# Last G of a CIN kernel in two parts and two banks, with other quads for ScalarE in tiles 6 and 7

### What does this kernel compute?

```python
def _cin_forward(x, weights, biases):        # x: (512, 39, 16) f32
    x0 = xk = x
    for idx, s in enumerate([128, 128, 128]):
        w = weights[idx].reshape(39, fk, s)  # fk: 39, then 128, 128
        out = einsum('bid,bjd,ijs->bsd', x0, xk, w) + biases[idx][None, :, None]
        outs.append(out); xk = out
    return sum(concatenate(outs[1:], axis=1), axis=-1)      # (512, 256)
```

### What was edited?

Tile 6 goes from four V quads to five, with k = 1, 3, 6, 8, 9 in place of 1, 5, 6, 8. Tile 7 keeps five, at k = 2, 4, 6, 8, 9 in place of 1, 3, 6, 8, 9. The fold of tile 6 moves from step 71 to step 73 and its G product from step 76 to step 77. The last G is made by two matmuls, of 13 and of 27 of the 40 column groups, into two banks (`bankg` and `banks[0]`); VectorE copies the first and ScalarE the second. The split was 9 and 31, in one bank, both copied by VectorE. The bias product of `y2_half(1)` is issued ahead of the last G.

```diff
-    "SVSSSVVSVS",
     "SVSVSSVSVV",
+    "SSVSVSVSVV",
-G_LAST = [(0, F // 4), (F // 4, GC)]
+G_LAST = [(0, F // 3), (F // 3, GC)]
-FOLD_STEP = [19, 26, 33, 42, 52, 64, 71]
-INTO_G_STEP = [25, 32, 39, 50, 62, 69, 76]
+FOLD_STEP = [19, 26, 33, 42, 52, 64, 73]
+INTO_G_STEP = [25, 32, 39, 50, 62, 69, 77]
+        bankl = [bankg, banks[0]]
...
+        def last_g(n):
+            lo, hi = G_LAST[n]
+            return bankl[n][:, 0:BT * (hi - lo)]
+        def last_g_home(n):
+            lo, hi = G_LAST[n]
+            return gs[:, lo:hi, BC - BT:BC], last_g(n).rearrange("p (i b) -> p i b", b=BT)
...
-            sp.wait_ge(s_gs, NT - 1)
-            sp.wait_ge(s_gl, len(G_LAST))
+            sp.wait_ge(s_gs, NT)
             sp.dma_start(y1, gs[:, F, :]).then_inc(s_out, 16)
...
             for n in range(2):
+                if n:
+                    act.wait_ge(s_g, NT + 1)
+                    nc.scalar.activation(*last_g_home(1), ACT.Copy).then_inc(s_gs, 1)
                 act.wait_ge(s_y, n + 1)
...
             dve.wait_ge(s_g, NT)
-            for lo, hi in G_LAST:
-                nc.vector.tensor_copy(gs[:, lo:hi, BC - BT:BC], g_bank(NT - 1)[:, lo:hi, :]).then_inc(s_gl, 1)
+            nc.vector.tensor_copy(*last_g_home(0)).then_inc(s_gl, 1)
...
+            def last_into_g():
+                pe.wait_ge(s_f, NT)
+                pe.wait_ge(s_gs, NT - 1)
+                for n, (lo, hi) in enumerate(G_LAST):
+                    nc.tensor.matmul(last_g(n), h1[:, :], xblk[:, NT - 1, BT * lo:BT * hi],
+                                     start=True, stop=True).then_inc(s_g, 1)
+            def y2_bias(n):
+                nc.tensor.matmul(banky[n][0:HB, 0:S], times_d[:, 0:HB], b2r[:, :], start=True, stop=False)
             def y2_half(n):
-                nc.tensor.matmul(banky[n][0:HB, 0:S], times_d[:, 0:HB], b2r[:, :], start=True, stop=False)
                 for i in range(F):
-                    for m, (first, _) in enumerate(G_LAST):
-                        if n and i == first:
-                            pe.wait_ge(s_gl, m + 1)
+                    if n and i == G_LAST[0][0]:
+                        pe.wait_ge(s_gl, 1)
+                    if n and i == G_LAST[1][0]:
+                        pe.wait_ge(s_gs, NT)
...
+            y2_bias(0)
             y2_half(0)
-            into_g(NT - 1)
-            pe.wait_ge(s_gs, NT - 1)
+            pe.wait_ge(s_v, QI * (len(V_AT) - RING + 1))
+            y2_bias(1)
+            last_into_g()
             y2_half(1)
```

More of the change, by code:

```diff
@@ L263, in build @@
         s_gs = sem("g_copied")
-        s_gl = sem("last_g_parts_copied")
+        s_gl = sem("last_g_first_part_copied")
         s_y = sem("y2_half_ready")
```

### What did one profiled run look like?

The page is one execution under the profiler, slowest core; times in us unless marked ns, Lnnn a source line. Parts: engine busy times, 40 slices in busy tenths (PEclk is TensorE's granted clock), DMA queues, the critical chain, the costliest instruction groups (busy, mean ns, idle before and its releaser), DMA issues.

```text
span 93.5 us, 1732 instructions; the slowest of 8 cores (91.9 to 93.5 us)
## 1 busy us (share of the span) xinstructions
PE 84.6 (91%) x506; PEld 65.6 (70%) x506; DVE 71.8 (77%) x187; ACT 61.8 (66%) x212; POOL 59.9 (64%) x59
## 2 busy tenths in 40 slices
PE   6989869499997999799999999999999999999860
PEld 2279648287864688488788888878887888867550
DVE  0148598699999943999999719999799963999532
ACT  2611551999719699658569937969987999960120
POOL 6007080894974999998964999990884795383000
PEclk9999999999888999999999999999999999999999
DMA  3899999999956999970000000000000000000010
GB/s 35 278 211 314 304 292 319 327 362 340 312 196 206 231 254 334 314 249 23 4 0 0 7 0 0 0 0 0 7 0 0 0 0 0 7 0 0 0 28 7
DMA packets 4829, 11.59 MB, mean 124 GB/s; under 512 B 827, under 2 KB 1444, under 8 KB 4820
## 3 DMA queue, kind: packets, MB, share of 16 engines
q1 hardware_dynamic: 4532, 10.96, 38.8%
q10 hardware_dynamic: 288, 0.52, 1.8%
HBM read 11.42 MB, written 0.07 MB: 123 GB/s over the span
## 4 chain that ended last, share of the span: by engine, by line
PE 41%; DVE 15%; ACT 11%; DMA 10%; POOL 7%; issue 6%; SPq 5%; POOLq 0%; DVEq 0%
DMA wf<-in_w 10%; ACT prod L499 7%; DVE slots L613 6%; POOL slots L668 6%; PE banks L678 5%; PE banks L681 5%; PE banks L677 5%; PE bankh L702 5%; PE bankv L677 5%; PE bankv L681 4%; PE bankv L678 4%; PE bankg L717 4%; ACT wh L457 3%; PE bankv L727 3%; DVE wl L333 3%
## 5 line engine op out<-in xcount | busy, mean ns | idle before, releaser
L499 ACT ACTIVATE prod<-banks,xc 128x128 f32<-128x128 f32 x180 | 49.8, 402 | 8.5 <-PE banks L681 7.9
L668 POOL TENSOR_TENSOR slots<-slots,prod 128x512 f32<-128x512 f32 x23 | 30.5, 1331 | 5.0 <-ACT prod L499 3.2
L613 DVE SCALAR_TENSOR_TENSOR slots<-bankv,xc,slots 128x128 f32<-128x128 f32 x100 | 27.1, 339 | 0.4 <-PE bankv L681 0.4
L677 PE MATMUL banks<-wh,h0h 128*128 128x512 f32 (+1 forms) x47 | 21.5, 458 | 0.7 <-ACT h0h L442 0.3
L681 PE MATMUL banks<-wh,h0l 128*128 128x512 f32 (+1 forms) x47 | 18.2, 388 | 0.0
L678 PE MATMUL banks<-wl,h0h 128*128 128x512 f32 (+1 forms) x47 | 18.1, 386 | 0.0
L664 POOL TENSOR_TENSOR slots<-prod 128x512 f32<-128x512 f32 x8 | 10.5, 1310 | 8.8 <-ACT prod L499 8.8
L555 DVE TENSOR_REDUCE h<-slots 128x128 f32<-128x1024 f32 x6 | 12.0, 1999 | 5.3 <-POOL slots L668 5.3
L677 PE MATMUL bankv<-wh,h0h 128*128 128x512 f32 x33 | 14.8, 449 | 1.4 <-POOL wl L333 0.8
L702 PE MATMUL bankh<-z,w0s 128*128 128x256 f32 (+2 forms) x50 | 14.1, 365 | 1.5 <-DVE z L367 1.4
L681 PE MATMUL bankv<-wh,h0l 128*128 128x512 f32 x33 | 13.0, 395 | 0.0
(11 more groups left out here) (64 smaller groups left out, 87.5 us busy)
## 6 DMA issues: line engine op xcount, KB each, us to landing
wf<-in_w SPq DMA_DIRECT2D x4, 512.0 KB, 10.3
w2s<-in_w SPq DMA_DIRECT2D x4, 512.0 KB, 10.4
x<-in_xz SPq DMA_DIRECT2D x3, 512.0 KB, 10.4
xblk<-in_xblocks SPq DMA_DIRECT2D x4, 320.0 KB, 13.5
x<-in_xz SPq DMA_DIRECT2D x3, 384.0 KB, 11.3
x<-in_xz SPq DMA_DIRECT2D x3, 256.0 KB, 12.1
prod<-in_w0pq ACTq DMA_DIRECT2D x2, 256.0 KB, 4.7
w2s<-in_w SPq DMA_DIRECT2D x1, 448.0 KB, 7.6
```

Source lines behind the costliest of these rows:

```text
L499: a = nc.scalar.activation(to[:, lane], banks[S_AT[t, k] % RING][:, lane], ACT.Copy, scale=xc[:, t, i:i + 1])
L613: nc.vector.scalar_tensor_tensor(out=part, in0=bankv[v % RING][:, m * S:(m + 1) * S], scalar=xc[:, t, i:i + 1], in1=part if n else seed, o ...
L668: nc.gpsimd.tensor_tensor(sums, sums, second, ALU.add).then_inc(s_q, 1)
L677: nc.tensor.matmul(o, ah, bh, start=start, stop=False)
```

### How fast was the old version?

| what | value |
|---|---|
| median of 3 runs | 94.97 us (94.28 to 94.98) |
| the profiled execution: its time, its span | 95.27 us, 93.5 us |
| spans of the 8 cores | 91.9 to 93.5 us |
| granted TensorE clock, last 40% of the span | full |
| TensorE busy | 91% of the span |
| VectorE, ScalarE, GpSimd busy | 77%, 66%, 64% |
| TensorE busy, 62.0 to 83.5 us | all of it |
| VectorE busy, 74 to 77 us, 77 to 80 us | 2.32 us, 1.35 us |
| ScalarE's copy of one whole G (128x320), at 83.28 us | 0.46 us |
| four y2 copies and adds behind the last matmul, to their end | from 90.44 us to 91.66 us |

### Did it help?

Change in run time: +0.45%.

The changed kernel takes 95.62 us (median of 20 runs) where the kernel before takes 95.14 us (20 runs): ratio 1.0045, 95% interval 1.0027 to 1.0064. It is slower, by 0.27 to 0.64%, some 0.4 us; 94.3 us was forecast, 0.7 us less than before.

The account below looks back on a forecast made before the run. TensorE never rests up to the last quad, near 83.6 us as before; only the tail chain moves. Last G 0.35 us earlier plus 0.35 us from it to the second y2 half: 0.7 off 94.97, 94.3 us, range 93.8 to 94.9.

Parts of the forecast that it names:

- VectorE's work from tile 7's first quad to the last fold: VectorE near the end: first quad at about 78.1 us, tile 6's fold to 80.7, four quads to 84.9, last fold about 86.35.
- The forecast of the last fold: Tail: last fold ends at about 86.35 us against 86.83; last G starts near 86.5 instead of 86.87, about 0.35 us gained.
- the four quads between: VectorE between tile 6's fold and the last fold: four quads from 80.7 to 84.9 us.
- The wait for GpSimd: Before tile 6's fold, VectorE idles 2.26 us for GpSimd's last sum; this goes, while one more VectorE quad costs 1.05 us.
- The tail: From last G's start to second y2 half: 1.14 us falls to about 0.8 with 104 columns first, 0.35 us gained.
- ScalarE's copy of the other 216 columns: In the second y2 half: takes under 0.46 us, hidden behind 13 fields of 0.061 us each.
- The strongest way to the other side: Later tile 5 fold and extra quad delay VectorE, TensorE stalls, kernel ends at about 95.3 us; slower given 0.06.
- the ring of three banks: VectorE, nearly full from 62 to 74 us, could fall behind these banks and stall TensorE; kernel then about 95.3 us.

### Why was the prediction wrong?

**What failed.** The prediction followed VectorE's work from tile 7's first quad to the last fold. It left some 1.5 us for the fold of tile 6, what its three adds (0.69, 0.42 and 0.29 us) span in the kernel before, and had it end at 80.7 us. Counted from the last h0 split and placed in that profile, it ended at 81.77 us. Nothing in the forecast asked what GpSimd would be doing at that time. With the fold two steps later, it met GpSimd's first sum of tile 7: the third add, 0.29 us alone, took 1.27 us on every core. That is the main cause of the loss: where the last fold was forecast 0.48 us earlier it came 0.68 us later, and 0.81 of these 1.16 us are the held add. Two runs show it: with GpSimd's sum made to wait for the fold, the add took 0.29 us, the last fold came 0.81 us earlier, and the ratio to the kernel before fell from 1.0045 to 0.9969; with this fold done by one reduce, GpSimd unmoved and VectorE given 0.55 us more to do, the last fold still came 0.43 us earlier. With only the quads and the two steps changed the end of the kernel came 0.67 us later, with only the new tail 0.31 us earlier; with both, 0.37 us later.

**The forecast of the last fold, without the collision.** The prediction put the last fold's end 0.48 us ahead of before and the last G at 86.5 us, 0.35 us gained. With the collision taken away, by GpSimd's sum behind the fold, the last fold was 0.13 us earlier and the last G 0.14 us. So that term was too large by 0.2 us even apart from the collision. Placed in the profile before, the fold of tile 6 then ended at 80.79 us (80.7 forecast) and the last fold at 86.68 us (86.35 forecast). Most of the difference is in the four quads between, 4.39 us where the forecast had 4.2, as VectorE then waits for TensorE within them. TensorE was ready for the last G 0.17 us before the fold let it start, so the fold set that start here too.

**The wait for GpSimd.** That the 2.26 us of idle time ahead of tile 6's fold would go was right. They went, but other time took their place: the extra quad (1.05 us), and new waits for TensorE of 0.53 us ahead of tile 6's second VectorE quad and of 0.39 us ahead of tile 7's first. That is 1.97 us; with the 0.98 us of the held add it makes 0.69 us more than was freed, and the last fold came 0.68 us later. The first of the two waits, in the kernel after:

```profile
71.79 1.13 DVE L626 SCALAR_TENSOR_TENSOR slots<-bankv,xc,slots 128x128 f32<-128x128 f32 x4 [0.53 <-PE bankv L693]
```

**The tail.** The last G in two parts and banks, with its bias product ahead, was forecast to gain 0.35 us from the last G's start to the second y2 half, 1.14 us down to 0.8. It measured 0.31 us, in a kernel with this part of the change alone as with the whole change. ScalarE's copy of the other 216 columns took 0.35 us and was hidden, as forecast. This term held.

**The strongest way to the other side.** The prediction named a way to a slower kernel, at 95.3 us, near the 95.62 us that came. The way was another one: VectorE late behind the ring of three banks, and TensorE stalled by it. That did not happen: TensorE ran on through tile 6 as before, and it was VectorE that waited for TensorE. So the closeness of that number is luck. TensorE did stall once, for the G of tile 6, which waited for the held fold; its first y2 half began 0.42 us later for it. But that half and the bias product behind it still ended 0.5 us ahead of the last fold, so that stall cost nothing by itself.

**The kernel before had shown it.** VectorE's multiply of 256 elements (both inputs in SBUF), in the timeline of the kernel before: once with only the last 0.18 us of a GpSimd instruction beside its start, and once 0.17 us behind the start of a GpSimd sum. First VectorE, then GpSimd:

```profile
19.11 0.46 DVE L367 TENSOR_TENSOR z<-x 128x256 f32<-128x256 f32 x1
...
23.74 1.39 DVE L367 TENSOR_TENSOR z<-x 128x256 f32<-128x256 f32 x1
```

```profile
17.89 1.40 POOL L333 TENSOR_TENSOR wl<-wf,wh 128x512 fp32r<-128x512 f32 x1
19.45 1.28 POOL L333 TENSOR_TENSOR wl<-wf,wh 128x512 fp32r<-128x512 f32 x1 [0.15 <-ACT wh L457]
...
23.57 1.28 POOL L664 TENSOR_TENSOR slots<-prod 128x512 f32<-128x512 f32 x1 [1.41 <-ACT prod L499]
```

The same operation takes 0.46 or 1.39 us, three times as long when it starts near the beginning of a GpSimd instruction (17.89 to 19.29 us in the first case, 23.57 to 24.85 in the second). A mean of one line hides this.

The Trainium skill states the rule in "SBUF — State Buffer", section "Who interferes with whom": a VectorE instruction with two SBUF inputs and a GpSimd instruction that reads SBUF take an exclusive lock, and the one issued later stands until the other is done. The traces agree for VectorE: 1.27 against 0.29 us. The section also says that on trn2 a `tensor_reduce` never contends; the fold by one reduce agrees, with 2.01 us beside a GpSimd sum. For GpSimd they agree only in part: its sum began with 0.21 us of VectorE's 0.42 us add left, and took 1.37 us in place of 1.28, 0.09 us longer. That the add is longer where GpSimd's sum runs beside it, and only there, is shown; that a lock is what holds the add rests on that section.

**What stays open.** The fold at step 72, ahead of tile 7's first VectorE quad, should by the times of these traces lie clear of GpSimd's sum as well; it was not tried.

### What carries over to other kernels?

Before moving a VectorE operation with two SBUF inputs, look at what GpSimd runs at its new time: if it can start inside a GpSimd instruction, price it at up to the rest of that instruction (here about 1 us for an add of 0.29), and look for it on the chain. The stall stands in the profile as busy time and not as a wait, so compare the duration of one instruction with its like elsewhere, not with the mean. Where they collide, it can pay to delay the GpSimd instruction that has slack, or to use a form of the VectorE operation that isn't held.

### What did the runs show of the hardware?

- An add of 128 elements on VectorE, both inputs in SBUF, took 0.29 us alone and 1.27 us when it started 0.25 us behind a GpSimd sum of 512 elements; it then ended 0.15 us behind that sum. All 16 cores of the two kernels with this placement showed 1.27.
- GpSimd lost less: its sum took 1.37 us when it started inside VectorE's 0.42 us add of 256 elements, with 0.21 us of that add left, 1.30 us beside a reduce, and 1.28 us when neither was there.
- VectorE's reduce of 1024 elements to 128 took 2.01 us with 1.09 us of a GpSimd sum beside it, 2.01 us at 41.56 us in the kernel before, where GpSimd was in its sums from 41.15 to 45.31 us, and 1.99 to 2.00 us where none was.
- VectorE's `scalar_tensor_tensor` with its first input in PSUM and its second in SBUF ran beside GpSimd's sums at its usual pace: 16 in 4.21 us with 2.71 us of GpSimd sums inside.
